# A graph transformer layer on one core: the tiles of its second half begin 32 bytes further on in SBUF

## What was changed

One tile that nothing reads or writes, 8 fp32 numbers (32 bytes) on each partition, is allocated ahead of n2T_hi. It moves n2T_hi, n2T_lo, h, h_hi, h_lo and both y tiles by 32 bytes. The instructions and their order stay as they are.

```diff
         x1_b2 = [sb(f"x1_b2{i}", [P, GG, D]) for i in range(2)]
 
+
+        sb("offset", [P, 8])
         n2T_hi = sb("n2T_hi", [P, DC, T], F32R)
         n2T_lo = sb("n2T_lo", [P, DC, T], F32R)
         h = sb("h", [P, 2, 2, T])
```

## The computation

```python
nx = _ln(x, ln1_g, ln1_b)
q = (nx @ wq + bq).reshape(b, s, H, HD).transpose(0, 2, 1, 3)    # k, v likewise
bias = jnp.where(adj_matrix > 0, 0.1 * edge_attr_matrix * adjf, -jnp.inf)[:, None]
scores = jnp.einsum('bhqd,bhkd->bhqk', q, k) / np.sqrt(HD) + bias
attn = jax.nn.softmax(scores, axis=-1)
out = jnp.einsum('bhqk,bhkd->bhqd', attn, v)
x1 = residual + (out @ wo + bo)
n2 = _ln(x1, ln2_g, ln2_b)
mlp = jax.nn.gelu(n2 @ w1 + b1, approximate=False) @ w2 + b2
return x1 + mlp
```

## Where the time went without the edit

| | before |
|---|---|
| median of 3 runs | 734.6 us (733.81 to 734.7) |
| the profiled execution | 732.75 us, its span 731.0 us |
| TensorE matmul busy | 722.6 us, 99%, x7500 |
| TensorE weight load busy | 706.1 us, 97% |
| VectorE busy | 602.9 us, 82% |
| ScalarE busy | 487.9 us, 67% |
| GpSimd busy | 279.5 us, 38% |
| mean granted TensorE clock | 1.00 |
| chain that ended last | TensorE 94% |

### Profiler output for the unedited kernel

One profiled execution on the slowest core, in us unless ns is written; L12 is line 12 of the kernel. 1 busy time (PEld: TensorE's weight loads), 2 busy tenths in 40 slices (PEclk: granted clock), 3 DMA queues, 4 the chain that ended last, 5 costly groups with the idle time before them and its releaser, 6 DMA issues.

```text
span 731.0 us, 22087 instructions
## 1 busy us (share of the span) xinstructions
PE 722.6 (99%) x7500; PEld 706.1 (97%) x7500; DVE 602.9 (82%) x2161; ACT 487.9 (67%) x1575; POOL 279.5 (38%) x328
## 2 busy tenths in 40 slices
PE   9899999999999999999999999999999999999998
PEld 8789999999999999999999999999999999999997
DVE  4999878798787888878798787988878888777873
ACT  3786757777567766657776576776657776667731
POOL 1354444323444323444223444233444224444310
PEclk9999999999999999999999999999999999999999
DMA  8101111101111100111101111110111101110000
GB/s 288 39 24 38 52 52 53 50 22 36 43 50 50 50 22 29 50 50 50 47 24 29 50 50 50 36 36 29 50 50 50 36 20 45 37 38 30 17 15 30
DMA packets 37539, 33.23 MB, mean 45 GB/s; under 512 B 2304, under 2 KB 37120, under 8 KB 37504
## 3 DMA queue, kind: packets, MB, share of 16 engines
q1 hardware_dynamic: 36416, 31.74, 14.2%
q10 hardware_dynamic: 1088, 1.05, 0.4%
HBM read 24.39 MB, written 8.39 MB: 45 GB/s over the span
## 4 chain that ended last, share of the span: by engine, by line
PE 94%; DVE 2%; DMA 1%; SPq 1%; issue 1%; POOL 0%; DVEq 0%; POOLq 0%
PE step L155 30%; PE mlp L160 25%; PE att L358 7%; PE mix L155 6%; PE mix L160 6%; PE att L160 6%; PE att L349 5%; PE mix L369 4%; PE step L385 3%; PE step L323 2%; DMA x_in<-in_x_dram 1%; DVE sneg L790 1%; SPq L186 1%; POOL prob L261 0%; DVE v L769 0%
## 5 line engine op out<-in xcount | busy, mean ns | idle before, releaser
L261 POOL TENSOR_TENSOR prob<-prob,rinv 128x512 f32<-128x512 f32 x128 | 130.6, 1042 | 384.3 <-DVE rinv L797 384.3
L643 ACT ACTIVATE prob<-sneg,mneg 128x128 f32<-128x128 f32 x512 | 198.4, 391 | 3.5 <-DVE mneg L790 2.0
L160 PE MATMUL mlp<-w_lo,h_hi 128*128 128x256 f32 x512 | 147.0, 287 | 0.0
L160 PE MATMUL mlp<-w_hi,h_hi 128*128 128x256 f32 x512 | 144.8, 283 | 0.0
L160 PE MATMUL mlp<-w_hi,h_lo 128*128 128x256 f32 x512 | 144.7, 283 | 0.0
L635 ACT ACTIVATE h<-step,bias_col 128x256 f32<-128x256 f32 x192 | 79.0, 473 | 84.4 <-DVE h_lo L739 43.5
L790 DVE CUSTOM_DVE_ANT_0 sneg<-att,edge_bias 128x128 f32<-128x128 f32 x512 | 114.6, 285 | 0.3 <-issue 0.2
L155 PE MATMUL step<-n2T_hi,w_lo 128*128 128x256 f32 x384 | 111.0, 289 | 0.0
L739 DVE TENSOR_TENSOR h_lo<-h,h_hi 128x512 fp32r<-128x512 f32 x128 | 99.5, 777 | 12.8
L155 PE MATMUL step<-n2T_hi,w_hi 128*128 128x256 f32 x384 | 108.5, 283 | 0.0
L155 PE MATMUL step<-n2T_lo,w_hi 128*128 128x256 f32 x384 | 108.3, 282 | 0.0
(11 more groups left out here) (115 smaller groups left out, 1911.5 us busy)
## 6 DMA issues: line engine op xcount, KB each, us to landing
x_in<-in_x_dram SPq DMA_DIRECT2D x32, 256.0 KB, 2.7
x_res<-in_x_dram SPq DMA_DIRECT2D x32, 256.0 KB, 2.7
out_dram<-y SPq DMA_DIRECT2D x32, 256.0 KB, 2.2
adj_in<-in_adj_dram SPq DMA_DIRECT2D x32, 128.0 KB, 2.5
w_raw<-in_L_gnn_w_dram SPq DMA_DIRECT2D x2, 1024.0 KB, 10.1
wq_raw<-in_L_gnn_wq_dram ACTq DMA_DIRECT2D x1, 256.0 KB, 3.7
wk_raw<-in_L_gnn_wk_dram ACTq DMA_DIRECT2D x1, 256.0 KB, 3.9
wv_raw<-in_L_gnn_wv_dram ACTq DMA_DIRECT2D x1, 256.0 KB, 5.8
```

The source lines that it names most:

```text
L160: mm = nc.tensor.matmul(psum, l, r[:, k, :], start=first and t == 0, stop=last and t == 2, skip_group_check=skip)
L261: pool.tensor_tensor(prob[:, j, heads, :], prob[:, j, heads, :], rinv[:, j, heads].unsqueeze(2).to_broadcast([P, 4, P]), ALU.mult).then_in ...
L643: e = act.activation(prob[:, j, hh, :], sneg[:, j, hh, :], ACT.Exp, bias=mneg[:, j, hh:hh + 1], scale=-1.0, accum_out=lsum[:, j, hh:hh + 1])
```

## A guess before measuring

The prediction took TensorE, 99% busy, to bound the kernel. Upward 3.8 us and downward 0.8 us made 4.6 us at most; it forecast 730.4 us, range 728.0 to 735.2 us, with 0.63 for faster by over 0.2%.

## Measured

The edit saved 0.86% of the run time.

| | before | after |
|---|---|---|
| median, runs of one chip | 734.25 us (733.81 to 734.7, 4 runs) | 727.87 us (727.09 to 728.57, 4 runs) |
| the profiled execution | 732.75 us, span 731.0 us | 728.57 us, span 726.7 us |

The kernel is faster by 6.4 us: the ratio is 0.9914, its 95% interval 0.9902 to 0.9925. The range of the prediction ended at 728.0 us, 0.1 us above the measured time.

The account below looks back on a forecast made before the run.

Parts of the forecast that it names:

- TensorE bounds the kernel and only the pace of something can change: Whole kernel: TensorE is busy 99% of the span; with only addresses shifted, time moves only if an operand's place sets speed.
- the upward product will run like the q projection, for up to 3.8 us: Upward product: 1,536 matmuls, from 0.1200 us each toward q's 0.1175, up to 0.0025 us less each, 3.8 us.
- the downward product gains some 0.0005 us per matmul, 0.8 us in all: Downward product from h: 1,536 matmuls at some 0.0005 us less each, 0.8 us, with h_hi, h_lo placed like oT to wo.
- the sum: TensorE's path: upward product 3.8 us plus downward product 0.8 us, 4.6 us at most.
- 4.6 us is the most that can be gained: Whole kernel: both products' gains lie on TensorE's path, which ends the kernel, so at most 4.6 us less.
- The rival that what other engines do in those stretches, and not the addresses, makes the difference of the paces: TensorE's matmul stretches: other engines' work may cause the gaps, then nothing moves; within 0.2% had chance 0.27.
- The slower way: Downward product: shifted activations loaded as weights cost 0.0017 us more per matmul, upward gains nothing; 2.6 us more, 737.2 us; slower, 0.10.
- VectorE's own operations show no dependence on place: VectorE: nxT_lo and n2T_lo both take about 0.68 us, so its operations do not depend on the tiles' place.

## Review

### Why the prediction was right in kind and short in size

The main cause of the 6.4 us is the distance in SBUF between the activations and the weights of a product. With both products' activations 32 bytes further from their weights, matmuls of the upward product start every 117.0 ns instead of every 119.7, and those of the downward product every 118.25 instead of 119.5. Two runs made one pair of distances in opposite ways: one moved n2T by 32 bytes and the h tiles by 64 and took 722.55 us; one left all activations in their places modulo 2,048 bytes, moved w1 by 32 bytes and w2 by 64 the other way, and took 722.46 us, with paces within 0.5 ns of the first. Moving every tile by 32 bytes changed nothing (ratio 1.0001). And the weight loads tell the distance of their own product: in every kernel in which the high and the low weights of a product stand at one place modulo 2,048 bytes, their median is 192 ns where the two operands lie 256 bytes apart and 187 to 189 ns at the other distances. It went down in the upward product alone when only n2T moved, and in the downward product alone when only h_hi and h_lo moved.

- That TensorE bounds the kernel and only the pace of something can change: right. It is 99% busy before and after, and a slot, the work on one group of graphs, went from 22.04 to 21.84 us; 32 times 0.20 us are the 6.4 us.
- That the upward product will run like the q projection, for up to 3.8 us: right, and slightly low. Its 48 matmuls of a slot gained 0.125 us, 4.0 us in all; its pace, 117.0 ns, is that of q, 117.3. With n2T alone moved and all else exactly in place the kernel took 730.68 us, 0.38% less, or 2.8 us. A part of the gain does not come with the product's own distance (36 matmuls took 4.21 us after the change and 4.25 with n2T alone, at the same 288 bytes); why is not shown.
- That the downward product gains some 0.0005 us per matmul, 0.8 us in all: this is the term that failed. It measured 1.25 ns per matmul, 1.9 us. With h_hi and h_lo alone moved the kernel took 731.2 us, 0.34% less, or 2.5 us. The prediction does not derive its 0.0005 us: the two products that it took as models, the output projection and v, showed 0.1183 and 0.1200 us, and so did the downward product itself in two places, so that its rows allowed anything from nothing to 0.0017 us. Its models also stood at other distances (96 and 1,952 bytes modulo 2,048) than the 288 bytes that h got. They agree modulo 64, but 64 bytes is not the period of the effect.
- Left out of the sum: the output projection, which the change doesn't touch, went from 119.0 to 117.4 ns per matmul, some 0.5 us in all. It did so in every run in which h_hi and h_lo both stood at 288 or 320 bytes from w2, the one with the weights moved included (117.6), and hardly with n2T alone moved (118.75). Why is not shown.
- That 4.6 us is the most that can be gained: not so, it was 6.4. The sum was called a bound though its downward term was a guess between two values and it had no term for a neighbouring product. The downward product brought 1.1 us more than its term, the output projection 0.5 and the upward product 0.2.
- The rival that what other engines do in those stretches, and not the addresses, makes the difference of the paces: not so for the main part. While the upward product runs, no other engine touches n2T, and yet moving n2T alone quickened it from 119.7 to 117.7 ns. For the 1.9 us of the downward product a part of the other engines' traffic is not excluded: where none of them worked on the tiles that moved, its pace went from 118.75 to 118.3 ns only.
- The slower way, by which activations loaded as weights from the shifted place would cost more: it did not come, they cost less.
- That VectorE's own operations show no dependence on place: the subtraction that makes h_lo took 777 ns before and 776 after.

How the reads hold each other up was not measured, only that the pace depends on this distance. Weight loads of 0.19 us are busy 96% of the span beside matmuls that are busy 99%: the weights of the next matmul are loaded while the present one streams. That the two reads meet in one part of the memory is a reading of this, not a finding. It is also not the whole account. In a run in which the low and the high weights stood at different distances (up 288 and 352, down 256 and 320) the loads were short and the upward product still ran at 119.8 ns and the downward one at 118.95.

The Trainium skill, in "SBUF — State Buffer", section "SBUF: two separate sides", states that on the engines' side only the port pair that VectorE and GpSimd share causes contention and that TensorE never waits on anyone; and "TensorE: Matmul & The Clock Gate", "Step-by-step: what each phase is for", that TensorE has two independent read ports, one for each operand. Here the pace of the downward product changed from 119.5 to 114.3 ns when, modulo 2,048 bytes, only w1 and w2 moved. Loads and streaming reads that never hinder each other would not explain that, and the measurement decides; where they hinder each other is open.

### What to carry to other kernels

Where matmuls follow each other without idle time and their start-to-start pace differs between products of one shape, look at where the tiles lie before looking for a wait: moving tiles by 32 or 64 bytes against each other took 0.9 to 1.5% off this kernel's time without one instruction more. The median duration of the weight loads (192 or 188 ns here) is a quick sign of which product is affected, though not of how much is to be gained. Try the distance between weights and activations of each product by itself. Keep everything else in place modulo a large power of two, and move the high and the low part of the weights together (a pad of 8 numbers behind the tile, meant to put the rest back, moved it by 64 bytes and quickened another product by 4%). Read the pace from starts, as the mean durations (283 to 281 ns for the downward product here) hardly show it.

### What the runs showed of the hardware that was not expected

The pace of 256-column fp32r matmuls with a weight load each, at a granted clock of 1.00, by the distance of the activations behind the weights, modulo 2,048 bytes:

| product | activations as | distance | ns from start to start |
|---|---|---|---|
| up | moving operand | 256 | 119.6 to 119.7 |
| up | moving operand | 288 | 116.9 to 117.7 |
| down | weights | 256 | 119.05 to 119.5 |
| down | weights | 288 | 118.25 to 118.4 |
| down | weights | 320 | 114.2 to 114.3 |
| q | moving operand | 1,952 | 117.0 to 117.3 |
| v | weights | 1,952 | 118.85 to 119.2 |

The step of 64 bytes for the h tiles was worth far more than that of 32, about 5 ns or 4% of each matmul, and it made the two kernels that had it (722.55 and 722.46 us) 5 us faster than the change itself. The period of the effect isn't known: 64 bytes is ruled out, as 256 and 320 differ, larger ones were not told apart. The distance is not all: of the four quarters of the downward product the one ahead of up took 1.42 us before and after the change, and the output projection changed by 1.2 to 1.6 ns with nothing of its own moved.

The weight loads split in two by the same distance. In the seven kernels whose high and low weights stand at one place modulo 2,048 bytes, each group of loads of a product at 256 bytes had a median of 192 ns, and each group of loads of the other dense products one of 187 to 189 ns. The kernel that parted high from low weights does not fit in: there the downward matmuls at 256 bytes loaded in 188 ns, and one group of v, at 32 bytes, in 193.
